# A two-layer expert kernel with a memory scan: memory applied from float16 halves, first chunk transposed on TensorE, first keys earlier, five instead of six shared chunks ahead of the routed tiles

**Profiler page.** One profiled execution on the slowest core, in us unless ns is written; L12 is line 12 of the kernel. 1 busy time (PEld: TensorE's weight loads), 2 busy tenths in 40 slices (PEclk: granted clock), 3 DMA queues, 4 the chain that ended last, 5 costly groups with the idle time before them and its releaser, 6 DMA issues.

```text
span 1233.4 us, 23538 instructions
## 1 busy us (share of the span) xinstructions
PE 1114.5 (90%) x7788; PEld 842.3 (68%) x7788; DVE 744.5 (60%) x1670; ACT 666.8 (54%) x1470; POOL 443.8 (36%) x505
## 2 busy tenths in 40 slices
PE   3993799999978999999999998799988899999996
PEld 2773588888865564555645545366667788888885
DVE  5689343333355878888887795515459433334458
ACT  6883255555544555756657566345545355555552
POOL 4200577777510212122121220111220477777510
PEclk9997799999998999999999999899989899999998
DMA  9672998897521120101201100326537566767557
GB/s 306 135 223 71 205 208 219 220 222 187 115 98 48 52 69 18 52 18 51 69 18 52 29 7 18 71 84 142 98 74 302 112 146 151 150 152 151 120 196 240
DMA packets 191682, 151.03 MB, mean 122 GB/s; under 512 B 155857, under 2 KB 164178, under 8 KB 190802
## 3 DMA queue, kind: packets, MB, share of 16 engines
q1 hardware_dynamic: 176306, 108.16, 34.2%
q0 software_dynamic: 14976, 40.91, 12.4%
q10 hardware_dynamic: 288, 0.46, 0.1%
HBM read 65.61 MB, written 46.66 MB: 91 GB/s over the span
## 4 chain that ended last, share of the span: by engine, by line
PE 70%; DVE 13%; ACT 5%; POOL 4%; DMA 4%; issue 3%; SPq 1%; DVEq 0%; POOLq 0%; ACTq 0%
PE ps L699 17%; PE ps L772 7%; PE ps L774 7%; PE ps L773 7%; PE ps L791 7%; PE ps L792 7%; PE ps L793 6%; PE ps L922 4%; PE ps L955 4%; PE ps L981 3%; DMA dyn<-dyn 2%; DVE dyn L1354 1%; DVE dyn L1531 1%; DVE ov_lo L1864 1%; DVE x L1594 1%
## 5 line engine op out<-in xcount | busy, mean ns | idle before, releaser
L1354 DVE SCALAR_TENSOR_TENSOR dyn<-dyn 128x512 f16<-128x512 f32 (+1 forms) x228 | 160.2, 710 | 279.2 <-ACT dyn L1061 278.9
L1112 ACT ACTIVATE dyn<-ps,cst 128x256 f32<-128x256 f32 x440 | 182.4, 465 | 266.8 <-PE ps L774 256.8
L772 PE MATMUL ps<-dyn,ov_hi 128*128 128x256 f16 x880 | 245.8, 279 | 15.6 <-DMA dyn<-dyn 15.6
L791 PE MATMUL ps<-ov_hi,dyn 128*128 (+1 forms) x880 | 241.1, 274 | 8.3 <-DVE dyn L1354 8.3
L773 PE MATMUL ps<-dyn,ov_hi 128*128 128x256 f16 x880 | 245.8, 279 | 0.0
L774 PE MATMUL ps<-dyn,ov_lo 128*128 128x256 f16 x880 | 245.7, 279 | 0.0
L792 PE MATMUL ps<-ov_hi,dyn 128*128 (+1 forms) x880 | 241.0, 274 | 0.0
L793 PE MATMUL ps<-ov_lo,dyn 128*128 (+1 forms) x880 | 240.9, 274 | 0.0
L612 POOL DMA_INDIRECT dyn<-xd,token x156 | 158.1, 1013 | 161.4 <-DVE token L1557 110.2
L620 POOL DMA_INDIRECT yt<-dyn,dest x156 | 156.2, 1001 | 86.2 <-DVE dyn L1419 44.1
L1061 ACT ACTIVATE dyn<-dyn 128x512 f16<-128x512 f32 (+1 forms) x235 | 154.4, 657 | 25.7 <-DVE dyn L1678 7.0
(11 more groups left out here) (226 smaller groups left out, 1739.0 us busy)
## 6 DMA issues: line engine op xcount, KB each, us to landing
dyn<-yt SPq DMA_DIRECT2D x32, 512.0 KB, 4.6
dyn<-w_experts SPq DMA_DIRECT2D x10, 512.0 KB, 5.1
spill_hi<-ov_hi SPq DMA_DIRECT2D x9, 512.0 KB
spill_lo<-ov_lo SPq DMA_DIRECT2D x9, 512.0 KB
x<-x_in SPq DMA_DIRECT2D x8, 512.0 KB, 6.7
b<-w_experts SPq DMA_DIRECT2D x8, 512.0 KB, 6.0
xd<-dyn SPq DMA_DIRECT2D x8, 512.0 KB, 4.3
qd<-b SPq DMA_DIRECT2D x8, 512.0 KB, 2.7
```

The source lines that it names most:

```text
L772: pe.matmul(dst, we_hi[:, w], moving(0, c), start=c == 0, stop=False)
L791: pe.matmul(dst, hh(u)[:, k, tok], we_hi[:, w], start=k == 0, stop=False)
L1112: act.activation(gel[:, k, :], P[(u % 2) * 2 + g][:, (k % 2) * TR:(k % 2 + 1) * TR], ACT.Gelu, scale=1.0 / (SX * SW), bias=cst[:, bass.ds( ...
L1354: return dve.scalar_tensor_tensor(dst, src, scale, hi, ALU.mult, ALU.subtract)
```

**Starting point.**

| | before |
|---|---|
| time, median of 3 (us) | 1235.16 (1233.1 to 1235.8) |
| the profiled execution's own time (us) | 1235.46 |
| its span (us) | 1233.4 |
| TensorE matmul busy | 1114.5 us, 90% |
| VectorE busy | 744.5 us, 60% |
| ScalarE busy | 666.8 us, 54% |
| GpSimd busy | 443.8 us, 36% |
| mean granted TensorE clock | 0.965 of full speed |

**Computes.**

```python
x = x + 0.5 * ffn(layernorm(x))      # 8 experts, top 2, plus one shared expert
x = x + attn(layernorm(x))           # memory scan over 8 chunks of 64 positions
x = x + 0.5 * ffn(layernorm(x))

def ffn(flat):                       # 4096 tokens of 256
    probs = softmax(flat @ router_w + router_b); top 2 give the weights
    shared = gelu(flat @ sw1 + sb1) @ sw2 + sb2
    routed = sum over the chosen e of w[e] * (gelu(flat @ rw1[e] + rb1[e]) @ rw2[e] + rb2[e])
    return shared + routed

def attn(x):
    alpha, theta, eta = sigmoid gates; k = rmsnorm(silu(x @ wk.T)); v = silu(x @ wv.T)
    # per chunk: one clipped gradient step with momentum on (w0, w1, ln)
    q = rmsnorm(silu(x @ wq.T))
    return q + rmsnorm(silu(q @ w0.T) @ w1.T, ln)    # the last memory, all chunks
```

**Patch.**

- In the applied memory, the hidden vectors and the second matrix are split into float16 halves (ScalarE copies the high half, VectorE subtracts for the low one), and the product is three float16 products in place of one in float32. The router of the second layer runs one chunk later, and the first ranking of that layer behind chunk 6.
- TensorE transposes the first normalised chunk into PSUM, and ScalarE and VectorE take its halves from there; the DMA transpose of that chunk is gone. The inputs are all loaded ahead of the weights of the second and later experts.
- Five chunks of shared tiles run ahead of the routed tiles of the first layer and three behind.
- Behind them, chunk 0 is taken back and normalised two tiles before the end, and its keys and values are projected ahead of the last tile's second product.
- The weights of the choices are worked out behind the tables, and not ahead of them, in both layers.

```diff
-BEFORE = (6, 4)
+BEFORE = (5, 4)
...
+        def turn(f):
+            return 1 - f if f < 2 else f
...
-        w1q = dyn[:, 16384:17408].rearrange("p (c d) -> p c d", c=IC)
+        w1q = half(dyn[:, 16384:17408]).rearrange("p (l c d) -> p l c d", l=2, c=IC)
         prq = tiles4(ov_lo[:, 4096:5120])
 
         def hTq(a):
             return ov_lo[:, (a % 2) * 2048:(a % 2 + 1) * 2048].rearrange("p (c t) -> p c t", c=IC)
+
+        def hq(a):
+            at = (8192, 12288)[a % 2]
+            return half(dyn[:, at:at + 2048]).rearrange("p (l c t) -> p l c t", l=2, c=IC)
...
-                sp.dma_start_transpose(fx(s).rearrange("p j l c t -> p (j l c) t"),
-                                       xhl(f).rearrange("p j l d -> p (j l d)")).then_inc(fx_ld[f % 4].sem, 16)
...
+                if f > 0:
+                    sp.dma_start_transpose(fx(s).rearrange("p j l c t -> p (j l c) t"),
+                                           xhl(f).rearrange("p j l d -> p (j l d)")).then_inc(fx_ld[f % 4].sem, 16)
...
-            load_x(1)
-            load_x(2)
-            load_weights(1)
-            load_x(3)
-            front_out(0, 0)
-            for M in range(4, NM):
+            for M in range(1, NM):
                 load_x(M)
-            load_weights(2)
             sp.wait_ge(dve_c.sem, dve_c.at(0, 4))
             sp.dma_start(xd[NOROW:NOROW + 1, :], zero[0:1, :]).then_inc(zdum.sem, 16)
-            for M in range(1, NM):
+            for M in (1, 0, 2, 3, 4, 5, 6, 7):
                 front_out(0, M)
-                if M == 6:
-                    load_weights(3)
+                if M == 0:
+                    load_weights(1)
+                elif M == 3:
+                    load_weights(2)
+            load_weights(3)
...
+            pe.wait_ge(dve_xn.sem, dve_xn.at(0))
+            for c in range(DC):
+                for j in range(NT):
+                    last = pe.transpose(P[4 + c][:, j * 128:(j + 1) * 128], xnf(0)[:, j, c * 128:(c + 1) * 128], ident)
+                last.then_inc(x0_ps.sem, 1)
             router(0, 0)
...
             tokens(0)
             for i in range(NTILE):
                 next_tile(routed_at(i))
             for M in range(BEFORE[0], NM):
                 for h in range(2):
                     next_tile(shared_at(0, M, h))
-            drain()
-
             def project_kv(c, j, dst):
...
                 project_kv(0, j, PA[j])
+            drain()
             pe.wait_ge(y_out.sem, y_out.at(LAST0))
             gates(0)
...
             def y_apply(a):
-                pe.wait_ge(zq_h.sem, zq_h.at(a))
-                if a > 0:
+                if a == 0:
+                    pe.wait_ge(wq_l.sem, wq_l.at(0))
+                else:
                     pe.wait_ge(pq_ok.sem, pq_ok.at(a - 1))
+                pe.wait_ge(hq_l.sem, hq_l.at(a))
                 for b in range(2):
                     for j in (2 * b, 2 * b + 1):
                         tok = slice(j * 128, (j + 1) * 128)
                         last = products(Y[b][:, (j % 2) * D:(j % 2 + 1) * D],
-                                        [(hTq(a)[:, k, tok], w1q[:, k, :]) for k in range(IC)])
+                                        [(hq(a)[:, i, k, tok], w1q[:, l, k, :]) for k in range(IC)
+                                         for i, l in ((0, 0), (1, 0), (0, 1))])
                     last.then_inc(yq_ps.sem, 1)
...
-                if M >= 2:
-                    router(1, M - 2)
+                if M >= 3:
+                    router(1, M - 3)
...
+                    router(1, NM - 3)
                     router(1, NM - 2)
                     positions(2)
...
+            split_weights(0)
+            for c in range(DC):
+                act.wait_ge(x0_ps.sem, x0_ps.at(0, c + 1))
+                copy(fx(0)[:, :, 0, c, :], P[4 + c][:, :].rearrange("p (j t) -> p j t", j=NT)).then_inc(x0_h.sem, 1)
+            front_high(0, 1)
             front_high(0, 0)
-            split_weights(0)
-            front_high(0, 1)
-            split_weights(1)
             for u in range(2 * BEFORE[0]):
                 hidden(u)
                 if u + 2 < NM:
                     front_high(0, u + 2)
-                elif u == 10:
-                    router_exp(0)
-                if 6 <= u < 11:
+                elif u == 6:
+                    split_weights(1)
+                if 6 <= u < 10:
                     split_weights(u - 4)
-            for k in range(7, NU):
+            router_exp(0)
+            for k in range(6, NU):
                 split_weights(k)
...
+            for M in range(BEFORE[0], NM):
+                if M == NM - 1:
+                    attn_high(0)
+                hidden(shared_at(0, M, 0))
+                hidden(shared_at(0, M, 1))
...
+                    if k % 2 == 1:
+                        act.wait_ge(zq_h.sem, zq_h.at(a, k + 1))
+                        to = slice(k - 1, k + 1)
+                        copy(hq(a)[:, 0, to, :], hTq(a)[:, to, :], SH).then_inc(hq_h.sem, 1)
...
             front_norm(0, 0)
+            dve.wait_ge(ln_sc.sem, ln_sc.at(0))
+            for j in range(NT):
+                dve.tensor_scalar(xnf(0)[:, j, :], x[:, 0, j, :], f_rs[0][:, j:j + 1], f_nb[0][:, j:j + 1],
+                                  ALU.mult, ALU.add).then_inc(dve_xn.sem, 1)
             front_norm(0, 1)
-            dve.wait_ge(sb2_h.sem, sb2_h.at(0))
-            low(sb2h[32:64, :], lnf[32:64, :], sb2h[32:64, :], SW).then_inc(sb2_l.sem, 1)
+            split_weights(0)
+            for c in range(DC):
+                dve.wait_ge(x0_h.sem, x0_h.at(0, c + 1))
+                last = dve.tensor_tensor(fx(0)[:, :, 1, c, :], P[4 + c][:, :].rearrange("p (j t) -> p j t", j=NT),
+                                         fx(0)[:, :, 0, c, :], ALU.subtract)
+            last.then_inc(fx_ld[0].sem, 16)
+            dve.wait_ge(small_h.sem, small_h.at(0))
+            low(sb2h[32:64, :], lnf[32:64, :], sb2h[32:64, :], SW).then_inc(small_l.sem, 1)
+            front_norm(0, 2)
+            front_low(0, 1)
+            front_norm(0, 3)
             front_low(0, 0)
-            front_norm(0, 2)
-            split_weights(0)
-            front_norm(0, 3)
-            front_low(0, 1)
             for u in range(2 * BEFORE[0]):
                 next_tile(u)
                 if u < 4:
                     front_norm(0, u + 4)
                 if 1 <= u < 7:
                     front_low(0, u + 1)
-                if u == 4:
+                if u == 6:
                     split_weights(1)
                 elif u == 5:
                     choose(0, 0, 0)
@@ -1642,12 +1675,9 @@
                 elif u == 9:
                     choose(0, 1, 0)
                     choose(0, 1, 1)
-                elif u == 10:
-                    split_weights(4)
-                    split_weights(5)
-                elif u == 11:
-                    place_rows(0, 1)
-            choice_weights(0)
+            split_weights(4)
+            split_weights(5)
+            place_rows(0, 1)
             place_experts(0)
             row_one_hots(0, 1)
             half_one_hots(0, 0)
@@ -1658,6 +1688,7 @@
             split_weights(7)
             split_weights(8)
             slot_rows(0)
+            choice_weights(0)
             halve_weights(0)
             for i in range(NTILE):
...
             for M in range(BEFORE[0], NM):
                 for h in range(2):
-                    if (M, h) == (NM - 1, 1):
+                    if (M, h) == (BEFORE[0] + 1, 1):
                         take_back(0, 0)
+                    next_tile(shared_at(0, M, h))
+                    if (M, h) == (BEFORE[0] + 1, 1):
                         attn_stats(0)
                         attn_xn(0)
                         attn_low(0)
-                    next_tile(shared_at(0, M, h))
+            gate_dots(0)
             drain()
-            gate_dots(0)
             k_done(0)
             gates(0)
...
+            def hidden_low(a):
+                for b in range(2):
+                    to = slice(2 * b, 2 * b + 2)
+                    dve.wait_ge(hq_h.sem, hq_h.at(a, b + 1))
+                    low(hq(a)[:, 1, to, :], hTq(a)[:, to, :], hq(a)[:, 0, to, :], SH).then_inc(hq_l.sem, 1)
...
+            hidden_low(0)
+            hidden_low(1)
             for M in range(NM):
                 add_memory(M)
                 front_norm(1, M)
-                if NB < M <= NB + 2:
-                    choose(1, 0, M - NB - 1)
+                if M + 2 < NM:
+                    hidden_low(M + 2)
                 if M < NM - 1:
                     front_low(1, M)
+                if M == NM - 2:
+                    choose(1, 0, 0)
+                    choose(1, 0, 1)
...
-                    choice_weights(1)
                     place_experts(1)
                 elif u == 5:
                     half_one_hots(1, 0)
@@ -1897,6 +1943,7 @@
                     tokens(1)
                     tile_tables(1)
                     slot_rows(1)
```

(97 more changed lines are left out.)

**After the run.** Change in run time: +0.74%.

| | before | after |
|---|---|---|
| time, median (us) | 1235.47 | 1243.74 |
| ratio, with 95% interval | | 1.0074 (1.0056 to 1.0092) |
| the profiled execution's own time, and its span (us) | 1235.46, 1233.4 | 1242.99, 1240.9 |
| TensorE busy (us) | 1114.5 | 1099.0 |
| VectorE busy (us) | 744.5 | 765.7 |

TensorE sheds 15.5 us of busy time, and the kernel is slower by 8.3 us. The sections of the page do not tell where; moments that both kernels have do. The last column is what changed between a moment and the one above it.

What follows compares the result with a forecast made beforehand. It took a DMA transpose, then VectorE, to bound the start; TensorE to have room behind that and bound only ahead of the memory's loop, a closed VectorE-GpSimd-ScalarE chain. Gains 9 - 1 + 3 + 1 = 12 us gave 1223 us, range 1213 to 1234.

Steps and rivals of the forecast that it cites:

- The loop is closed and the change leaves it alone: Applied memory: 12.76 us per turn through VectorE, GpSimd and ScalarE stays; TensorE's 1.7 us less per chunk mostly off the path.
- Three us ahead of the loop: Applied memory, before its loop: TensorE does bound there, so the float16 product gains 3 us.
- The routed tiles of the first layer 9 us earlier: Start: 4 us from the new transposes, 3.6 us from one chunk fewer ahead, 1.2 us from moved choice weights; about 9 us.
- the 4.8 us that were taken off VectorE's chain: Ahead of the first layer's routed tiles: 3.6 us for one chunk fewer, 1.2 us for choice weights moved behind the tables.
- The moved chunk, plus 1 us: Chunk behind the routed tiles costs TensorE about 10 us, but fills its waits (6.4 us and more); stage put at plus 1 us.
- the forecast's terms without the memory: Routed tiles 9 us earlier, moved chunk 1 us later, second layer's choice weights 1 us gained; the memory's 3 us left out.
- The choice weights of the second layer, 1 us: Second layer: working out the weights of the choices behind the tables gains 1 us.
- The slower case that the forecast named: Splits add 2 us to each of eight turns, late weight loads eat the start's gain: 1251 us; slower at all 0.08.

**Why the prediction was wrong.**

The forecast was 12 us faster, 1223 us; measured were 1243.7 us against 1235.5, 8 us slower. The main cause is the order of VectorE's work in the loop that applies the final memory, in two places. A turn is the time from one chunk's memory output to the next one's; six turns grew by 8.0 us together, and the seventh and last by 8.6. First, the split of the hidden vectors into float16 halves was put right behind the statistics of a chunk, where GpSimd computes that chunk's scale: GpSimd's operations take longer beside the split, and each of six turns takes 14.50 us, where five of them had taken 12.76 and the sixth, which held half of the ranking, 15.25. With the split held back until the scale is done, and nothing else changed, the kernel took 1234.7 us (ratio 0.9998). Second, the ranking moved behind chunk 6, with the router of chunk 4 waiting for it ahead of chunk 7's product: TensorE stood still for 17.5 us and the last turn took 21.5 in place of 12.9 us. With router and ranking where they had been it took 1235.2 us (1.0006), and with both mended 1225.6 us (0.9927).

The steps one by one:

- **The loop is closed and the change leaves it alone: this failed.** The sum counted no loss in the loop. It read rightly that a turn of 12.76 us is a chain through VectorE, GpSimd and ScalarE and not TensorE's work: with both orders mended the turns are 12.76 us again with TensorE busy for 33.87 in place of 37.98 us out of 38. But it weighed the new work only against ScalarE's idle time. VectorE's two splits were not placed in the turn at all. They fit its idle time too (with the wait added they end 0.84 us before its next work), and yet they cost, because they ran while a link of the chain ran on GpSimd: 0.20 and 1.01 us became 1.07 and 1.86. VectorE's two splits lost nothing by it, 2.33 us beside GpSimd and 2.36 us behind it. Two such operations added to the kernel before, whose results nobody reads, gave the same 14.5 us in each of five turns, and a ratio of 1.0084 together with the ranking that they pushed back in the sixth. The Trainium skill has a rule for it, in "SBUF — State Buffer", section "SBUF: two separate sides": a VectorE operation with two inputs in SBUF and a GpSimd operation that reads SBUF share a pair of ports as an exclusive lock, and the loser "fully blocks". The trace agrees: the first GpSimd operation ends when about half of the two splits' 2.33 us is over, and the second, which ends 0.85 us after both splits, was let through about when they ended, its usual length being 1.01. No run gives VectorE's operations another form, so the runs show the stretching and what it costs, and the lock as its reason rests on that page and on this timing.
- **The router's and the ranking's new places: this failed too, as they were put at nothing.** They cost 8.6 us in the last turn and gave back 2.5 in the one before, where half of the ranking had stood. The forecast did not ask what stands behind the router in TensorE's order. The granted clock went with it: from 901 to 912.4 us TensorE ran nothing, at 0.50 of full speed, the lower level, and the product of chunk 7 behind that took 6.93 us, where the product of chunk 6 took 5.40 us at 1.00 in the kernel with both orders mended.
- **Three us ahead of the loop: right.** From the scan's last update to chunk 0's memory output the time fell from 28.05 to 24.58 us, 3.5 us. With the memory's part put back as it had been, that stretch was 27.91 us, so the gain is the float16 product's.
- **The routed tiles of the first layer 9 us earlier: this failed.** The gather began 0.8 us later. TensorE's first router product did start earlier, at 16.04 in place of 19.24 us, and its wait of 3.3 us for the second chunk's transpose, ahead of the third tile, is gone. But VectorE reached the first ranking at 66.69 in place of 63.93 us. ScalarE, ahead of it, waited 9.1 in place of 4.7 us for normalised rows to be stored, which frees the buffer of the chunk after next. Behind the ranking the 4.8 us that were taken off VectorE's chain came to 2.0 (55.2 in place of 57.2 us from the ranking to the gather), as ScalarE waited 6.0 us in one piece for the fourth expert's weights, loaded late. With both orders of the loop mended, and besides the second expert's weights (the shared one counts as the first) split two tiles earlier and the fourth's loaded one chunk earlier, the gather began at 119.0 us in place of 122.0, though the total did not move (0.9938 against 0.9927). That the stored rows caused the rest is read from the waits; no run tried it alone.
- **The moved chunk, plus 1 us: somewhat better.** From the gather to the scan's first step the kernel took 1.9 us less, with the moved chunk's two tiles more in it; its longest wait for VectorE's low halves of a tile there fell from 6.4 to 0.6 us. (Each is one profile; a second one of the same program as before took 1.2 us less there than the first.) Without the memory's part the kernel took a ratio of 0.9978, 2.7 us less, where the forecast's terms without the memory (9 minus 1 plus 1) came to 9.
- **The choice weights of the second layer, 1 us: in line.** From chunk 7's memory output to the gather the time fell from 50.0 to 48.0 us. With the memory's part, the router and the ranking put back as they had been, so that only the weights' place differed there, it was 48.4 us: about 1.5 us, from one profile.

The slower case that the forecast named, 2 us more in each of eight turns, came near in size to the 1.74 us in each of six; but it put them down to the amount of the new work, and did not look at which engine would be running beside it. The same work at another moment left the turns at 12.76 us.

**What to carry to other kernels.**

An engine's idle time in a loop says how much work fits, not where. Before new work is placed on VectorE, see what GpSimd runs at that moment: if a small GpSimd operation is a link of the chain, put the VectorE operation behind it, even with a wait. When a piece of work is moved in one engine's order, list what stands behind its consumers on the other engines; here a router product that nobody needed soon held up the product that everybody waited for. And an engine that is busy for 37.98 of 38 us need not be the one that sets the time: where a chain through other engines has the same length, taking work off the full engine changes nothing.

**What the hardware showed unexpectedly.**

- Two VectorE operations of 1.2 us each, with two inputs in SBUF, stretched two GpSimd operations on 4 columns from 0.20 and 1.01 to 1.07 and 1.86 us. The profile books the blocked time as busy time of GpSimd and names no wait, so only the length of a small operation, beside the same one elsewhere, gives it away.
- Parts of the kernel that no edit touched end at different moments: up to the last update of the scan the kernel before and the same kernel with the two idle operations are one program, and reached it at 792.27 and 790.06 us. Four profiles of the kernel after's program up to there (the kernel after itself, the two with one order of the loop mended and the one with both) reached it at 789.04, 791.18, 792.53 and 790.04 us. Differences of 2 to 3 us at such a mark, the 3.2 us of the kernel after among them, are not to be read as gains without the ratio of many runs.
